# FFN weights turned by DMA as int8 pairs and unpacked by ScalarE, with a new order of spread, scan and gate products

### Which function is being tuned?

```python
x = x + attn(cond(x, itok_B_0_7))       # cond: dense 512x512 + top-2 of 8 experts, rank 16
x = x + ffn(cond2(x, itok_B_0_2))       # cond2: dense 512x512 + a LoRA chosen by label

# attn: Mamba2, 512 -> 8192 gate + 8192 hs + 2048 B and C + 128 dt; 128 heads of 64, 8 groups, one chunk of 128
hBC = silu(causal_conv4(hBC) + conv_b);  dt = softplus(dt + dt_bias)
L = exp(segsum(-exp(A_log) * dt));       Y = (C B^T * L) (hs * dt) + D * hs
y = Y * silu(gate);  y = y * rsqrt(mean_of_group(y*y) + 1e-5) * norm_weight;  return y @ out_proj_w.T

# ffn, D = 512, I = 1376: weights and activations are rounded to whole numbers of -127..127
ws = max(|W|, axis=1, keepdims=True) / 127;  Wq = round(W / ws)     # Wg, Wu: I x D; Wd: D x I
q, s = quant(rmsnorm(x))
h = silu((q @ Wgq.T) * s * wsg.T) * (q @ Wuq.T) * s * wsu.T
q2, s2 = quant(h);  out = (q2 @ Wdq.T) * s2 * wsd.T
```

### What was edited?

- The rounded weights are written as int8. Two tiles of 128 columns are interleaved byte by byte, so that one int16 holds a pair; the DMA turns int16 tiles, one transpose to a unit, into `pair_t`, and ScalarE (`unpack`) writes the two bytes of each pair as bf16 into `guT` and `wdT`. A down unit has 11 tiles: five pairs and one padded with zeros.
- The raw units are loaded, measured, rounded and turned later: unit 0 is loaded behind weight 8 and no longer between weights 3 and 4; the last unit is turned behind `c2wt` and unpacked behind the copy `wsT`.
- The spread is over 128 rows, of which 80 are zero, and stands right behind the turn of hs; the gate projection follows the conv projection, and the scan product comes behind it. On VectorE and ScalarE the scan, the measuring, the gate activation and the scaling are put in an order to match.

```diff
-PRE_UNITS = 1
+PAIR = 2 * P
+DOWN_PAIRS = FF // PAIR
+TURNED = DOWN_PAIRS + 1
...
-        pick = sb("pick", [PARTS * PICK, PICK], BF16)
+        pick = sb("pick", [P, PICK], BF16)
...
-        rows = sb("rows", [PARTS * PICK, QH, SEQ], BF16)
+        rows = sb("rows", [P, QH, SEQ], BF16)
...
-        q_raw = [sb(f"q_raw{i}", [P, FP], BF16) for i in range(TURN_SLOTS)]
+        q_raw = [sb(f"q_raw{i}", [P, TURNED * P], I16) for i in range(TURN_SLOTS)]
+        pair_t = [sb(f"pair_t{i}", [P, TURNED, P], I16) for i in range(TURN_SLOTS)]
...
         def unit_of(q):
 
-            return q + PRE_UNITS if q + PRE_UNITS < N_UNITS else None
...
+            return q - 1 if 0 <= q - 1 < N_UNITS else None
...
             def turn_raw(u):
 
                 sy.wait_ge(raw_kept, u + 1)
-                if u < N_GU:
-                    for i in range(GU_UNIT):
-                        n = GU_UNIT * u + i
-                        sy.dma_start_transpose(guT[:, :, n * P:(n + 1) * P], q_raw[u % TURN_SLOTS][:, i * DM:(i + 1) * DM]
-                                               ).then_inc(turned[u % TURN_SLOTS], 16)
-                else:
-                    sy.dma_start_transpose(wdT[:, :, (u - N_GU) * P:(u - N_GU + 1) * P], q_raw[u % TURN_SLOTS][:]
-                                           ).then_inc(turned[u % TURN_SLOTS], 16)
+                need(sy, unpacked, u - TURN_SLOTS + 1)
+                pairs = GU_UNIT * DM // PAIR if u < N_GU else TURNED
+                sy.dma_start_transpose(pair_t[u % TURN_SLOTS][:, 0:pairs, :], q_raw[u % TURN_SLOTS][:, 0:pairs * P]
+                                       ).then_inc(turned[u % TURN_SLOTS], 16)
...
@@ -332,21 +327,17 @@
                 if i == 0:
                     sy.dma_start(cw[:], conv_w).then_inc(conv_loaded, 16)
                     sy.dma_start(cb[:], conv_b).then_inc(conv_loaded, 16)
-                if i == 3:
-                    load_raw(0)
-                if i == 4:
-                    sy.dma_start(dcol[:], d_col).then_inc(par_loaded, 16)
-                    sy.dma_start(ncol[:], norm_col).then_inc(par_loaded, 16)
+            sy.dma_start(dcol[:], d_col).then_inc(par_loaded, 16)
+            sy.dma_start(ncol[:], norm_col).then_inc(par_loaded, 16)
             load_w(6)
             load_w(7)
-            load_raw(1)
             load_w(8)
             load_wo(0)
             for q in range(NQ):
-                if q < N_UNITS - 2:
-                    load_raw(q + 2)
-                if q >= 2:
-                    turn_raw(q - 2)
+                if q < N_UNITS:
+                    load_raw(q)
+                if q >= 4:
+                    turn_raw(q - 4)
                 if 2 * q + 9 < NBC + 2 * NQ:
                     load_w(2 * q + 9)
                 if 2 * q + 10 < NBC + 2 * NQ:
@@ -358,11 +349,13 @@
                 if q == 3:
                     sy.dma_start(lat[:], lora_at).then_inc(lora_loaded, 16)
                     sy.dma_start(lbt[:], lora_bt).then_inc(lora_loaded, 16)
-            turn_raw(N_UNITS - 1)
+            turn_raw(NQ - 4)
             sy.dma_start(rms_s[:], spread_of(rms_w).to_broadcast([P, DM])).then_inc(adapter_loaded, 16)
+            turn_raw(NQ - 3)
 
             sy.wait_ge(proj_done, NBC + 2 * NQ)
             sy.dma_start(c2wt[:, :, RL:], cond2_wt).then_inc(adapter_loaded, 16)
+            turn_raw(NQ - 2)
...
+            pool.wait_ge(rows_zero, 1)
...
                 pool.wait_ge(raw_round, u + 1)
 
-                need(pool, turned[u % TURN_SLOTS], turns_before(u))
-                n = GU_UNIT * DM if u < N_GU else FP
-                nc.gpsimd.tensor_scalar(q_raw[u % TURN_SLOTS][:, 0:n], raw[u % RAW_SLOTS][:, 0:n], 1.0, -ROUND, ALU.mult, ALU.add).then_inc(raw_kept, 1)
+                need(pool, turned[u % TURN_SLOTS], 16 * (u // TURN_SLOTS))
+                data, to = raw[u % RAW_SLOTS], q_raw[u % TURN_SLOTS][:].bitcast(I8)
+                n = GU_UNIT * DM if u < N_GU else DOWN_PAIRS * PAIR
+                last = nc.gpsimd.tensor_scalar(to[:, 0:n].rearrange("p (t r j) -> p t j r", r=P, j=2),
+                                               data[:, 0:n].rearrange("p (t j r) -> p t j r", r=P, j=2), 1.0, -ROUND, ALU.mult, ALU.add)
+                if u >= N_GU:
+
+                    pool.wait_ge(q_zero, TURN_SLOTS)
+                    last = nc.gpsimd.tensor_scalar(to[:, n:].rearrange("p (c j) -> p c j", j=2)[:, :, 0], data[:, n:], 1.0, -ROUND,
+                                                   ALU.mult, ALU.add)
+                last.then_inc(raw_kept, 1)
...
-            for u in range(PRE_UNITS):
-                round_raw(u)
-                keep_raw(u)
             for q in range(NQ):
                 if q == 6:
                     select_lora()
                 if unit_of(q) is not None:
                     round_raw(unit_of(q))
                     keep_raw(unit_of(q))
-                if q == EARLY:
+                if 2 <= q <= EARLY and q % 2 == 0:
                     group_root(q // 2 - 1)
                 if q < NQ - 1:
                     squares(q)
-                if 2 <= q < EARLY and q % 2 == 0:
-                    group_root(q // 2 - 1)
             group_root(NG - 1)
 
             pool.wait_ge(ssqf_done, 1)
@@ -552,6 +551,22 @@
 
                 need(act, sq_steps, 2 * q - 1)
                 A(sq[:], xg[q % 2][:].rearrange("p i t -> p (i t)"), ACT.Square).then_inc(sq_done, 1)
+
+            def unpack(u):
+
+                act.wait_ge(turned[u % TURN_SLOTS], 16 * (u // TURN_SLOTS + 1))
+                pairs = pair_t[u % TURN_SLOTS][:].rearrange("p t r -> p (t r)").bitcast(I8).rearrange(
+                    "p (t r j) -> p t j r", t=TURNED, j=2)
+                if u < N_GU:
+                    for i in range(GU_UNIT):
+                        n = GU_UNIT * u + i
+                        last = A(guT[:, :, n * P:(n + 1) * P].rearrange("p (t j) r -> p t j r", j=2),
+                                 pairs[:, KT // 2 * i:KT // 2 * (i + 1), :, :], ACT.Copy)
+                else:
+                    cols = slice((u - N_GU) * P, (u - N_GU + 1) * P)
+                    A(wdT[:, 0:2 * DOWN_PAIRS, cols].rearrange("p (t j) r -> p t j r", j=2), pairs[:, 0:DOWN_PAIRS, :, :], ACT.Copy)
+                    last = A(wdT[:, 2 * DOWN_PAIRS, cols], pairs[:, DOWN_PAIRS, 0, :], ACT.Copy)
+                last.then_inc(unpacked, 1)
 
             row_of = lambda a: a.rearrange("(a n) -> a n", a=1)
             act.dma_start(crt[:], cond_rt).then_inc(crt_loaded, 16)
@@ -595,6 +610,11 @@
             gate_act(0)
             conv_act(NBC + 1)
             for q in range(NQ):
+                if q >= 4:
+                    unpack(q - 4)
+                if q == NQ - 1:
+                    unpack(NQ - 4)
+                    unpack(NQ - 3)
                 if q == NQ - 2:
 
                     decay(q + 1)
@@ -605,21 +625,22 @@
                     decay(q + 1)
                 if 0 < q < NQ - 2:
                     conv_act(NBC + q + 1)
+                if q + 1 < NQ:
+                    gate_act(q + 1)
+                if q == NQ - 3:
+
+                    conv_act(NBC + NQ - 1)
+                if q + 1 < NQ and q % 2:
+                    decay(q + 1)
                 normed(q)
                 if q < NQ - 1:
                     squares(q)
-                if q + 1 < NQ:
-                    gate_act(q + 1)
-                if q == NQ - 3:
-
-                    conv_act(NBC + NQ - 1)
-                if q + 1 < NQ and q % 2:
-                    decay(q + 1)
 
             act.wait_ge(conv_done, NBC + NQ)
             A(last_sq[:], xg[(NQ - 1) % 2][:], ACT.Square).then_inc(last_sq_done, 1)
             act.wait_ge(wsT_ready, 1)
             A(wsT[:], psS[0][0:GU + KT, 0:P], ACT.Copy).then_inc(wsT_kept, 1)
+            unpack(NQ - 2)
 
             act.wait_ge(x1t_ready, 1)
             A(x1t[:, 0:2, :], psT[:, 0:2 * P].rearrange("p (k c) -> p k c", c=P), ACT.Copy).then_inc(x1t_low, 1)
@@ -653,15 +674,15 @@
             V = nc.vector
             V.memset(warm[:], 1.0).then_inc(warm_ready, 1)
             V.memset(wide_rt[:], 0.0).then_inc(rt_zero, 1)
+            V.memset(rows[:], 0.0).then_inc(rows_zero, 1)
             V.memset(ones[:], 1.0).then_inc(dve_consts, 1)
             dve.wait_ge(consts, 7)
-            V.tensor_tensor(pick[:], ident[0:PARTS * PICK, 0:PICK], ident[0:PARTS * PICK, PICK:2 * PICK], ALU.add
-                            ).then_inc(dve_consts, 1)
+            V.tensor_tensor(pick[:], ident[:, 0:PICK], ident[:, PICK:2 * PICK], ALU.add).then_inc(dve_consts, 1)
             for b in range(QH // 2):
                 last = V.tensor_tensor(keep_gt[:, b, :], keep_ge[:], ident[:], ALU.subtract)
             V.tensor_copy(ident_b[:], ident[:])
             dve.wait_ge(dve_consts, 2)
-            V.tensor_tensor(pick[:], pick[:], ident[0:PARTS * PICK, 2 * PICK:3 * PICK], ALU.add).then_inc(dve_consts, 1)
```

(74 more changed lines are left out.)

### What did one profiled run look like?

The page is one execution under the profiler, slowest core; times in us unless marked ns, Lnnn a source line. Parts: engine busy times, 40 slices in busy tenths (PEclk is TensorE's granted clock), DMA queues, the critical chain, the costliest instruction groups (busy, mean ns, idle before and its releaser), DMA issues.

```text
span 269.4 us, 5065 instructions; the slowest of 8 cores (266.8 to 269.4 us)
## 1 busy us (share of the span) xinstructions
PE 259.4 (96%) x1880; PEld 204.3 (76%) x1880; DVE 208.4 (77%) x534; ACT 131.9 (49%) x273; POOL 82.7 (31%) x129
## 2 busy tenths in 40 slices
PE   8798989999999999999999999999999999999995
PEld 6798989897787787878787878787878777545444
DVE  4234998999699779869895979698969898632594
ACT  2046456773764547253726363654457356521320
POOL 2025230242514232448334132425242702200250
PEclk9999999999999999999999999999999999999999
DMA  6999999999999999999999999999999998403301
GB/s 100 308 303 331 307 341 344 350 341 331 276 318 284 352 279 345 255 381 288 350 279 359 325 312 374 296 353 276 374 243 384 365 300 162 158 0 99 156 2 39
DMA packets 31047, 74.36 MB, mean 276 GB/s; under 512 B 19747, under 2 KB 20175, under 8 KB 24239
## 3 DMA queue, kind: packets, MB, share of 16 engines
q1 hardware_dynamic: 30727, 73.82, 90.7%
q0 software_dynamic: 144, 0.20, 0.2%
q10 hardware_dynamic: 152, 0.02, 0.0%
HBM read 69.33 MB, written 0.37 MB: 259 GB/s over the span
## 4 chain that ended last, share of the span: by engine, by line
PE 79%; DMA 9%; SPq 4%; DVE 3%; POOL 1%; issue 1%; ACT 1%; DVEq 0%; POOLq 0%; ACTq 0%
PE psG L1013 22%; PE psH L1013 20%; PE psO L1091 18%; DMA wq<-in_w 9%; PE psY L1063 6%; PE psS L1042 3%; PE psT L1054 3%; PE psH L1091 3%; SPq L295 1%; POOL gs L505 1%; PE psY L1178 1%; SPq L328 1%; SPq L325 1%; PE psS L1178 1%; PE psH L1236 1%
## 5 line engine op out<-in xcount | busy, mean ns | idle before, releaser
L1013 PE MATMUL psH<-hT,wq 128*128 128x128 f32 x576 | 67.5, 276 | 2.4 <-DMA wq<-in_w 2.4
L1013 PE MATMUL psG<-hT,wq 128*128 128x128 f32 x576 | 69.0, 278 | 0.0
L1013 PEld LDWEIGHTS psG<-hT,wq 128*128 128x128 f32 x576 | 65.7, 192 | 3.4 <-issue 3.2
L1013 PEld LDWEIGHTS psH<-hT,wq 128*128 128x128 f32 x576 | 65.7, 192 | 2.8 <-DMA wq<-in_w 1.4
L730 DVE SCALAR_TENSOR_TENSOR cv<-psH,cw,cv 128x127 f32<-128x127 f32 (+2 forms) x216 | 56.8, 337 | 2.2 <-ACT cv L518 2.2
L518 ACT ACTIVATE cv<-psH,cb,cw 128x128 f32<-128x128 f32 x72 | 27.1, 456 | 55.3 <-PE psH L1013 55.3
L1091 PE MATMUL psO<-wo,xn 128*128 128x512 f32 x112 | 51.1, 598 | 0.0
L745 DVE TENSOR_TENSOR_SCAN LM<-psS,keep_gt 128x512 f32<-128x512 f32 x32 | 37.2, 1202 | 0.0
L1091 PEld LDWEIGHTS psO<-wo,xn 128*128 128x128 f32 x112 | 20.1, 190 | 19.8 <-issue 14.0
L548 ACT ACTIVATE xn<-xg,ncol 128x128 f32<-128x128 f32 x64 | 20.3, 389 | 26.4 <-DVE xg L769 26.4
L398 POOL TENSOR_TENSOR sq<-sq 128x256 f32<-128x256 f32 x15 | 11.9, 792 | 66.9 <-ACT sq L554 66.9
(11 more groups left out here) (223 smaller groups left out, 253.7 us busy)
## 6 DMA issues: line engine op xcount, KB each, us to landing
wq<-in_w SPq DMA_DIRECT2D x36, 1024.0 KB, 14.4
wo<-out_w SPq DMA_DIRECT2D x16, 1024.0 KB, 13.6
raw<-w_gate_up SPq DMA_DIRECT2D x11, 512.0 KB, 15.8
raw<-w_down SPq DMA_DIRECT2D x4, 704.0 KB, 15.1
gu_s<-ws_dram SPq DMA_DIRECT2D x1, 1408.0 KB, 6.9
cwt<-cond_wt SPq DMA_DIRECT2D x4, 256.0 KB, 8.5
c2wt<-cond_wt SPq DMA_DIRECT2D x1, 1024.0 KB, 5.6
guT<-q_raw SPq DMA_TRANSPOSE x22, 14.1
```

What stands on the lines that cost most here:

```text
L1013: last = M(ps[:, t * P:(t + 1) * P], wq[i % W_SLOTS][:, k, t * P:(t + 1) * P], hT[:, k, :], start=k == 0, stop=k == KT - 1)
```

### What were the times without the change?

| | |
|---|---|
| time, median of 3 runs | 271.57 us (271.15 to 272.73) |
| profiled execution, span of the slowest core | 269.4 us (the eight: 266.8 to 269.4) |
| busy in the span: PE, PEld | 259.4 us (96%), 204.3 us (76%) |
| busy in the span: DVE, ACT, POOL | 208.4 (77%), 131.9 (49%), 82.7 us (31%) |
| chain that ended last | PE 79%, DMA 9%, SPq 4%, DVE 3% |
| HBM read | 69.33 MB |
| transposes | 22 for guT, 4 for wdT; median 14.1 and 9.8 us from issue to landing |
| mean granted clock of TensorE | 1.000 |

### What was predicted before the run?

The prediction took gapless TensorE work from about 43 to 236 us as the bound, so only order and shape of products count there. Terms: -1.5 - 0.5 - 1.2 + 1.0 + 0.5 = -1.7 us, giving 270.0 us, range 267.0 to 273.4.

### What happened to the run time?

The kernel now needs 2.6% more time.

| | before | after |
|---|---|---|
| time, median | 271.57 us | 278.63 us (277.38 to 279.51, 5 runs) |
| ratio to before | | 1.0256, 95% interval 1.0210 to 1.0302 |
| profiled execution, span of the slowest core | 269.4 us | 276.9 us (the eight: 270.4 to 276.9) |
| mean granted clock of TensorE, by core | 0.998 to 1.000 | 0.963 to 0.988 |

The change makes the kernel 2.6% slower.

A forecast was written before the change was run, and what follows sets the result against it.

The forecast's parts named there:

- the list of what stands against the gain: ScalarE's unpacking at the end: +1.0 us ahead of the copy of x1t, +0.5 us ahead of the last scaling.
- the chain up to 236 us: From about 43 us to 236 us: TensorE work without a gap, some 12.8 us per block of four projection tiles.
- The strongest way to the other side: Blocks: switch cost stays with 128 rows, 3 us more; with late unpacking in full 274 us; slower in all 0.23.
- the block order and the 128-row spread: Blocks: about 0.1 us gained per block, 1.5 us in all; squares moved ahead of the scan perhaps 0.5.
- the early gain of 1.2 us: Early weight loads: raw weights no longer stand before the fifth and sixth load, where the wait is 1.12 us: -1.2.
- the unpacking at the end: End: ScalarE's last down unit, about 1.65 us, ahead of the copy of x1t, only 0.64 us idle there: about +1.0.
- The +0.5 for three units ahead of the last scaling: End: three units unpacked on ScalarE, 5 us, may hold back the last output product: +0.5 us.

### Why was the prediction wrong?

The forecast was 270.0 us, 1.6 less than before; measured were 278.63, 7.1 more.

**The main cause: VectorE's order in the last two blocks makes TensorE wait 5.2 us, and the clock falls with the wait.** The diff takes the FFN's raw units two blocks later, so that VectorE measures one (1.8 us) in block 13 and one in block 14, where it measured none before. In block 13 it puts the taps of the convolution of block 15 (3.1 us) and the measuring ahead of y, the scan's output, on which ScalarE's next steps hang; in block 14 it puts the other measuring and the mask products ahead of the mean (`r_col`) that frees the bank psT. With VectorE measuring behind y of block 13 and behind X of block 15 (the input of the last scan product), and taking the mean ahead of the last mask products, and with nothing else touched, the kernel took 0.9986 of the time before (0.9949 to 1.0023) where the change took 1.0256. The taps stayed ahead of y in that run, so it is the measuring and the place of the mean that decide.

On the slowest core the loss of 7.5 us is made of 4.9 us of waiting, 2.5 us in which the last products ran at a granted clock down to 0.50 (of the two levels the lower, 1.2 GHz), 3.0 us at 0.81 in the tail (from the sum of the last squares to the end), and 0.9 us of tail that a core at full clock has too; against it stand 3.8 us won before. Putting a wait of 4.44 us into the kernel before, 4.1 more than it had, cost 6.1 us, 2.0 of them by the clock.

**The step that failed** is the list of what stands against the gain. The prediction costed the moved products of TensorE and the new work of ScalarE, and said nothing of the moves on VectorE, which is 77% busy. It took the chain up to 236 us for TensorE work without a gap; but in the kernel before TensorE already waited 0.34 us, at 230.2 us, for that very mean (r_col) ahead of the last turn of hs. So there was no slack at this place, and the diff put a measuring of 1.8 us and the mask products ahead of it. The strongest way to the other side was also misnamed: it was the cost of a switch that stays with 128 rows, at 274 us; that cost did go away.

**Right: the blocks.** The sum had 2.0 us for the block order and the 128-row spread; the stretch from the first to the last spread went from 181.8 to 179.0 us, 2.8. With the spread over 48 rows in its new place the stretch was 183.5 us, worse than before: the order alone loses 1.7 us, and the full rows win 4.5. The Trainium skill states in "TensorEngine Tiling (Array Packing)", Key Properties, that a change of the tiling mode drains the engine. The trace agrees in the times, without showing a drain: products behind a 48-row or a 64-column product took 0.19 to 0.20 us more in their group, and behind a 128-row spread nothing more.

**Not shown: the early gain of 1.2 us.** The slowest core did reach its first spread 1.2 us earlier (41.7 for 42.9), but the mean over the cores moved by 0.7 us only. In four of five other runs with the same early order the slowest core reached it at 43.4 to 44.2 us. Over all of them the means are 40.5 to 41.2 us, against 41.2 and 40.8 in two runs with the old order: no gain is shown. The wait for the sixth weight load was gone, but the one for the second, up to 1.51 us before, reached 3.14 us on single cores. One core's row didn't forecast what taking 0.5 MB out of the queue wins.

**Right in kind: the unpacking at the end.** +1.0 was forecast for the last unit ahead of the copy of x1t; the tail at full clock went from 27.8 to 28.5 us, 0.7. The +0.5 for three units ahead of the last scaling didn't show in the changed kernel, whose chain was late elsewhere; with VectorE's order mended it showed as 0.7 us of a wait of 0.96.

**So with the order mended the change is a draw.** 2.8 us won in the blocks; 2.2 lost in the last blocks (waits of 1.18 and 0.96 us) and 0.7 in the tail. The fewer DMA packets (22504 for 31047) won little, if anything: before, three of the eight cores waited 0.25 to 0.46 us for a weight load in the blocks, the slowest core not at all, and after no core did. Whether the fewer packets or the later loads of the raw units took these waits away is not shown.

**Left open: the 0.81.** By the trace, and by the mean clocks of the executions without one, it came on pairs of neighbouring cores in all five executions of the change, and in all four with the spread over 48 rows on top, so the denser blocks aren't needed. It came also in all six with the waits filled by small products, so the waits aren't needed either. It wasn't seen with a single wait of 4.44 us in the kernel before, nor with VectorE's order mended; with one wait of 3.08 us left in the change, the mean clocks suggest it in one execution of four. What brings it wasn't found; it is about 3.0 of the 7.5 us.

### What carries over to other kernels?

When a diff reorders several engines, walk the last iterations on each, and not only the steady loop: a steady loop with slack hides an order that the last iterations show. Look for the short dependent step (here a 0.1 us mean that frees a bank) and ask what now stands ahead of it in its engine's list, work that came from an earlier iteration included. And price a wait of TensorE of 3 us or more at more than its length: here 4.1 us more of waiting cost 6.1.

### What did the runs show of the hardware?

- With idle stretches of TensorE of 3.41 and 4.44 us the granted clock fell to 0.50, that is 1.2 GHz, for some us, on every core; with one of 3.08 us on four of eight cores, with one of 2.49 us on three, with one of 1.18 us on none. With the waits of 1.83 and 3.41 us filled by small products it stayed at 1.00 there. The Trainium skill has this in "TensorE: Matmul & The Clock Gate", Part 1: the idle state of the array is 1.2 GHz. The trace agrees.
- A third level, 0.81, held to the end on some cores while others of the same die had 1.00. The same part of that page of the Trainium skill tells of a peak-current limiter that takes a whole die to 13/16 (81.2%) once three of its cores run dense matmuls. The level agrees with the 0.81. The rest doesn't: in the kernel before, eight cores ran with TensorE 96% busy at 1.00, and in the changed one cores 0 and 1 had 0.81 and cores 2 and 3 of the same die 1.00. The measurement decides.
- A product of 128x512 on VectorE that takes 0.69 us took 1.57 while GpSimd rounded a raw unit beside it (xg of block 15 with VectorE's order mended, 236.15 us, GpSimd busy from 235.74 to 238.83). The mask products show the same: in the kernel before, four took 2.47 us in block 14 with GpSimd idle; in the change, the two right ahead of the mean took 2.33 us, with GpSimd rounding from 229.19 to 230.78 us, where two took 1.29 us a little earlier. So about 1.0 us of the wait of 3.41 us may come from this, by an estimate from these rows. That the one slows the other wasn't tested.
